# Transposes from the gather buffer, five PSUM products and four native pairs per tile in a recommender kernel

### What is the reference?

```python
e = jnp.stack([tbl_0[ids[:, 0]], ..., tbl_47[ids[:, 47]]], axis=1)   # 512 x 48 x 32
x0 = xk = jnp.transpose(e, (0, 2, 1))                                # b k f
for i, (W, b) in enumerate(((W0, b0), (W1, b1))):
    cross = jnp.einsum('bkf,bkg->bkfg', x0, xk).reshape(B, K, F * xk.shape[2])
    z = jax.nn.relu(jnp.einsum('bkc,cd->bkd', cross, W) + b)         # 128 columns
    if i != 1:
        xk, direct = jnp.split(z, 2, axis=2)                         # 64 and 64
    else:
        direct = z
    results.append(direct)
z = jnp.concatenate(results, axis=2).sum(axis=1)
h = jnp.concatenate([z, dense_ctx], axis=1)
h = jnp.maximum(h @ W_top1 + b_top1, 0.0)
h = jnp.maximum(h @ W_top2 + b_top2, 0.0)
y = h @ W_top3
```

### Which lines change?

`grouped`, `sums0`, `sums1` and `finish` go. A gather takes rows of 32 samples, four groups of 12 features on the partitions, into one of three buffers; two transposes of 128 x 96 per tile take them out of it, and ScalarE's copy reorders. The order of numbers and samples in a tile changes with it, so the ReLUs of what is summed write with a stride, and the first layer's ReLU becomes two instructions. `x_dram` is saved in pieces of 64 numbers. The doubled rows for the mix chunk come from a DRAM copy of their own. The kinds of the pairs become 8 P, 5 D and 4 N (before: 8, 4 and 5) in another order. The top weights get memory of their own and are loaded at tile 4.

```diff
-KIND = "PNPDPNPDPNDPNPDNP"
+KIND = "PDPNPDPNDPNDPPDNP"
...
-PARTS = [4, 4, 2, 2]
...
+PART = 32
+QUARTERS = P // PART
+GATHERS = F // QUARTERS
+PARTS = B // PART
+KT = COLS // PART
+HALF = KT // 2
+XROWS = GATHERS * HALF
+GATHER_BUFS = 3
...
-START_RIGHT = {0: (0, 2), 1: (0, 4), 2: (0, 5), 3: (0, 5), 4: (1, 4), 5: (1, 4), 6: (1, 8), 7: (1, 8)}
+START_RIGHT = {0: (0, 5), 1: (0, 5), 2: (0, 5), 3: (0, 5), 4: (1, 4), 5: (1, 4), 6: (1, 8), 7: (1, 8)}
...
-START_RELU0 = (1, 2)
+START_RELU0 = (0, 5)
...
-    done = [min(len(todo), 2 * x if x < 2 else 7 * x - 5 if x < 14 else 93 + 25 * (x - 14) // 4) for x in (s, s + 1)]
+    done = [min(len(todo), 2 * x if x < 2 else 6 * x + 2) for x in (s, s + 1)]
...
-        grouped = sb("grouped", [P, 2, F // 2, K], F32)
-        rows = sb("rows", [P, F, ROW_BLOCKS * K], F32)
+        rows = sb("rows", [P, GATHER_BUFS, GATHERS, K], F32)
...
+        def save_x(queue, t):
+            queue.dma_start(x_dram[t % LEFTS].rearrange("(q j) (k c) -> (j k) q c", q=QUARTERS, k=HALF),
+                            x_sb[:].rearrange("p q h s -> p q (h s)")).then_inc(x_saved, 16)
+        def double_x(queue, t):
+            src = x_dram[t % LEFTS].rearrange("(b v) c -> b v c", v=V)[:, U:, :]
+            queue.dma_start(x_mix[t % LEFTS], src.unsqueeze(1).broadcast_to([NBX, 2, U, COLS])) \
+                .then_inc(x_doubled, 16)
...
-                        put_rows(sp, n, range(PARTS[PART_LIST[n][0]]))
...
             def transpose(t):
-                n, ns, kt, k0 = tile_place(t)
-                m, p = PART_LIST[n]
-                if PARTS[m] > 1:
-                    pe.wait_ge(rows_in[n], 16 * PARTS[m])
-                else:
-                    pe.wait_ge(gathered[n], 16 * gathers_in(n))
+                pe.wait_ge(gathered[t // 2], 16 * GATHERS)
...
-                for k in range(kt):
-                    last = nc.tensor.transpose(right[0:F, ROWS_BANK, k::kt],
-                                               rows[here, :, m % ROW_BLOCKS * K + k0 + k], ident[here, here])
+                flat = rows[:, t // 2 % GATHER_BUFS].rearrange("p j k -> p (j k)")
+                for h in range(2):
+                    last = nc.tensor.transpose(right[0:XROWS, ROWS_BANK, h * P:(h + 1) * P],
+                                               flat[:, t % 2 * 2 + h::K // HALF], ident[:])
...
             def relu0(t):
                 act.wait_ge(contracted, max(DONE[t, j] for j in range(NP0)))
                 if t >= 2:
+                    act.wait_ge(y_saved, 16 * (t - 1))
+                nc.scalar.activation(y[0:HID, t % 2, :], acc0[0:HID, :], ACT.Relu, bias=bias0[0:HID]) \
+                    .then_inc(y_ready, 1)
+                if t >= 2:
                     act.wait_ge(summed0, t // 2)
-                    act.wait_ge(y_saved, 16 * (t - 1))
-                nc.scalar.activation(y[:, t % 2, :], acc0[:], ACT.Relu, bias=bias0[:]).then_inc(y_ready, 1)
+                nc.scalar.activation(by_sample(y[HID:P, t % 2, :]), by_k(acc0[HID:P, :]), ACT.Relu,
+                                     bias=bias0[HID:P]).then_inc(y_direct, 1)
...
-                nc.scalar.activation(z[:, t % 2, :], acc1[:], ACT.Relu, bias=bias1[:]).then_inc(z_ready, 1)
+                nc.scalar.activation(by_sample(z[:, t % 2, :]), by_k(acc1[:]), ACT.Relu, bias=bias1[:]) \
+                    .then_inc(z_ready, 1)
```

More of the change, by code:

```diff
@@ L22 @@
 TILES = B * K // COLS
-TPB = TILES // NBLK
 U, V = 8, 16
@@ L53 @@
 SLOTS = NA + 1
-ROW_BLOCKS = 2
-PARTS = [4, 4, 2, 2]
-PART_LIST = [(m, p) for m in range(NBLK) for p in range(PARTS[m])]
-PART_NO = {x: n for n, x in enumerate(PART_LIST)}
-FIRST_TILE = [m * TPB + p * (TPB // PARTS[m]) for m, p in PART_LIST]
+PART = 32
[6 more added lines that the diff above has]
+GATHER_BUFS = 3
 GATHERED_FIRST = 2
@@ L96, in relu0_place @@
     return START_RELU0 if t == 0 else (t, ACT_RELU0)
[L99 to L107, removed]
-    m, p = PART_LIST[n]
[L110 to L117, removed]
 def gathers_of_step(s):
-    todo = [(n, j) for n in range(GATHERED_FIRST, len(PART_LIST)) for j in range(gathers_in(n))]
-    done = [min(len(todo), 2 * x if x < 2 else 7 * x - 5 if x < 14 else 93 + 25 * (x - 14) // 4) for x in (s, s + 1)]
+    todo = [(n, j) for n in range(GATHERED_FIRST, PARTS) for j in range(GATHERS)]
+    done = [min(len(todo), 2 * x if x < 2 else 6 * x + 2) for x in (s, s + 1)]
     return todo[done[0]:done[1]]
@@ L160 @@
 DONE = contraction_counts()
-PARTS_TO_FINISH = sum(1 for m, _ in PART_LIST if PARTS[m] < 4)
-PARTIAL = min(m for m in range(NBLK) if PARTS[m] < 4) * TPB // 2
-PARTIAL_SAMPLES = P // 2
 def build(nc, ids, bases, dense, table, w0_plain, w0_split, w1_plain, w1_split, b0, b1, wt1, bt1, wt2, bt2, wt3,
@@ L184, in build @@
         factors = sb("factors", [P, 2 * NP0], F32)
-        idx = sb("idx", [P, IDX_AT[-1]], I32)
-        idx_base = sb("idx_base", [P, IDX_AT[-1]], I32)
-        grouped = sb("grouped", [P, 2, F // 2, K], F32)
-        rows = sb("rows", [P, F, ROW_BLOCKS * K], F32)
+        idx = sb("idx", [P, PARTS * GATHERS], I32)
+        idx_base = sb("idx_base", [P, PARTS * GATHERS], I32)
+        rows = sb("rows", [P, GATHER_BUFS, GATHERS, K], F32)
         ident = sb("ident", [P, P], F32)
-        x_full = sb("x_full", [F, COLS], F32)
+        x_sb = sb("x_sb", [XROWS, QUARTERS, 2, PART], F32)
         left = sb("left", [P, LEFTS * SLOTS, COLS], F32)
@@ L210, in build @@
         h_in = sb("h_in", [P, 2, B], F32)
-        rows_flat = rows[:].rearrange("p f k -> p (f k)")
-        top1 = rows_flat[:, 0:2 * N1].rearrange("p (c n) -> p c n", c=2)
-        top2 = rows_flat[:, 2 * N1:2 * N1 + N1 // P * N2].rearrange("p (n c) -> p n c", c=N2)
+        top1 = sb("top1", [P, 2, N1], F32)
+        top2 = sb("top2", [P, N1 // P, N2], F32)
         h1 = left[:, 0:N1 // P, :]
@@ L232, in build @@
         idx_ready = sem("idx_ready")
-        gathered = [sem(f"gathered{n}") for n in range(len(PART_LIST))]
-        rows_in = [sem(f"rows_in{n}") for n in range(len(PART_LIST))]
+        gathered = [sem(f"gathered{n}") for n in range(PARTS)]
         x_stored = sem("x_stored")
         x_saved = sem("x_saved")
[L237 to L240, removed]
+        left_two = [sem(f"left_two{n}") for n in range(2)]
+        left_four = [sem(f"left_four{n}") for n in range(2)]
+        left_mix = [sem(f"left_mix{n}") for n in range(2)]
+        x_doubled = sem("x_doubled")
         landed = [sem(f"landed{g}") for g in range(NG)]
@@ L264, in build @@
         y_ready = sem("y_ready")
+        y_direct = sem("y_direct")
         y_saved = sem("y_saved")
@@ L268, in build @@
         summed1 = sem("summed1")
-        h_ready = sem("h_ready")
         top_mm = sem("top_mm")
@@ L274, in build @@
         block = ctx.enter_context(nc.Block())
-        x_dram = nc.dram_tensor("x_dram", (LEFTS, NBX, V + SHIFTS - 1, COLS), F32, kind="Internal").ap()
+        x_dram = nc.dram_tensor("x_dram", (LEFTS, F, COLS), F32, kind="Internal").ap()
+        x_mix = nc.dram_tensor("x_mix", (LEFTS, NBX, 2, U, COLS), F32, kind="Internal").ap()
         y_dram = nc.dram_tensor("y_dram", (2, HID, COLS), F32, kind="Internal").ap()
[L279 to L286, removed]
+        def save_x(queue, t):
[5 more added lines that the diff above has]
+                .then_inc(x_doubled, 16)
         def put_left(queue, t, a):
-            b, half = divmod(a, V // U)
             queue.dma_start(left[:, t % LEFTS * SLOTS + 1 + a, :],
-                            x_dram[t % LEFTS, b, U * half:U * (half + 1), :].unsqueeze(0).broadcast_to([V, U, COLS])) \
-                .then_inc(left_two if a < 2 else left_four, 16)
+                            x_dram[t % LEFTS, U * a:U * (a + 1), :].unsqueeze(0).broadcast_to([V, U, COLS])) \
+                .then_inc((left_two if a < 2 else left_four)[t % 2], 16)
         def put_left_mix(queue, t, b):
@@ L296, in put_left_mix @@
             queue.dma_start(left[n * b:n * (b + 1), t % LEFTS * SLOTS + MIX, :],
-                            x_dram[t % LEFTS, b, U:V, :].unsqueeze(1).broadcast_to([U, SHIFTS, COLS])) \
-                .then_inc(left_mix, 16)
+                            x_dram[t % LEFTS, V * b + U:V * (b + 1), :].unsqueeze(1).broadcast_to([U, SHIFTS, COLS])) \
+                .then_inc(left_mix[t % 2], 16)
         def put_right_x(queue, t, g):
+            b = RIGHT[g][1]
             queue.dma_start(right_sb[:, g, :],
-                            x_dram[t % LEFTS, RIGHT[g][1], 0:V, :].unsqueeze(1).broadcast_to([V, U, COLS])) \
+                            x_dram[t % LEFTS, V * b:V * (b + 1), :].unsqueeze(1).broadcast_to([V, U, COLS])) \
                 .then_inc(landed[g], 16)
         def put_right_mix(queue, t, b):
-            n, src = U * SHIFTS, x_dram[t % LEFTS, b, U:V, :]
-            queue.dma_start(right_sb[n * b:n * (b + 1), RIGHT.index(("x", "mix")), :],
+            n, src, g = U * SHIFTS, x_mix[t % LEFTS, b], RIGHT.index(("x", "mix"))
```

(157 more changed lines are left out.)

5 lines of the change are left out of this document (removed).

### What does the profiler show before the change?

The page is one execution under the profiler, slowest core; times in us unless marked ns, Lnnn a source line. Parts: engine busy times, 40 slices in busy tenths (PEclk is TensorE's granted clock), DMA queues, the critical chain, the costliest instruction groups (busy, mean ns, idle before and its releaser), DMA issues.

```text
span 988.2 us, 10809 instructions
## 1 busy us (share of the span) xinstructions
PE 882.4 (89%) x3368; PEld 598.8 (61%) x3368; DVE 820.8 (83%) x723; ACT 572.2 (58%) x746; POOL 799.4 (81%) x455
## 2 busy tenths in 40 slices
PE   0059969899898989989799999999899989999998
PEld 0036646566665766766566656666566666766664
DVE  4227859889797998969799996999899998999991
ACT  1134636557564756756466655667477656766652
POOL 6357859889898888979799997999899967777761
PEclk9989979899998999989899998999999999999999
DMA  4556654665665566555566675666556676556120
GB/s 135 136 128 158 185 143 123 154 171 156 148 155 130 138 167 170 159 147 148 116 152 173 172 182 133 160 164 163 137 140 167 173 181 169 158 157 157 45 71 7
DMA packets 107580, 144.01 MB, mean 146 GB/s; under 512 B 38737, under 2 KB 42065, under 8 KB 107170
## 3 DMA queue, kind: packets, MB, share of 16 engines
q1 hardware_dynamic: 100002, 139.02, 53.8%
q0 software_dynamic: 6144, 3.16, 2.4%
q10 hardware_dynamic: 1376, 1.15, 0.5%
HBM read 132.79 MB, written 8.13 MB: 143 GB/s over the span
## 4 chain that ended last, share of the span: by engine, by line
PE 73%; DMA 13%; SPq 9%; issue 2%; POOL 2%; ACT 1%; DVE 1%; POOLq 0%; ACTq 0%
PE acc L485 22%; PE acc L496 16%; PE acc L497 15%; PE acc L507 15%; DMA rows<-grouped 5%; DMA y_dram<-y 4%; SPq L313 3%; PE right L465 3%; SPq L284 2%; DMA x_dram<-x_full 2%; POOL grouped L415 1%; SPq L290 1%; DMA right_sb<-x_dram 1%; SPq L296 1%; SPq L301 1%
## 5 line engine op out<-in xcount | busy, mean ns | idle before, releaser
L423 POOL TENSOR_TENSOR prod_lo<-prod,prod_hi 128x1024 fp32r<-128x1024 f32 x256 | 611.4, 2399 | 131.2 <-ACT prod_hi L723 128.4
L652 DVE TENSOR_TENSOR prod<-right,left 128x1024 f32<-128x1024 f32 x416 | 491.5, 1218 | 126.3 <-issue 44.5
L496 PE MATMUL acc<-prod_hi,w_hi 128*128 128x512 f32 x768 | 314.6, 410 | 28.9 <-ACT prod_hi L723 20.0
L485 PE MATMUL acc<-prod,w_full 128*128 128x512 f32 x640 | 308.4, 605 | 0.8 <-ACT z L736 0.8
L497 PE MATMUL acc<-prod_hi,w_lo 128*128 128x512 f32 x768 | 308.9, 402 | 0.0
L507 PE MATMUL acc<-prod_lo,w_hi 128*128 128x512 f32 x768 | 306.5, 481 | 1.2 <-POOL prod_lo L423 1.1
L723 ACT CAST prod_hi<-prod 128x1024 fp32r<-128x1024 f32 x256 | 268.1, 1048 | 56.6 <-DVE prod L652 56.3
L415 POOL DMA_INDIRECT grouped<-in_tables,idx x192 | 186.8, 973 | 36.0 <-issue 30.8
L507 PEld LDWEIGHTS acc<-prod_lo,w_hi 128*128 128x128 f32 x768 | 146.9, 192 | 97.5 <-issue 73.3
L496 PEld LDWEIGHTS acc<-prod_hi,w_hi 128*128 128x128 f32 x768 | 148.8, 194 | 67.6 <-issue 21.1
L485 PEld LDWEIGHTS acc<-prod,w_full 128*128 128x128 f32 x640 | 124.2, 194 | 94.8 <-issue 80.0
(11 more groups left out here) (39 smaller groups left out, 78.8 us busy)
## 6 DMA issues: line engine op xcount, KB each, us to landing
left<-x_dram SPq DMA_DIRECT2D x189, 256.0 KB
right_sb<-y_dram SPq DMA_DIRECT2D x128, 256.0 KB, 3.8
right_sb<-x_dram SPq DMA_DIRECT2D x95, 256.0 KB, 3.8
left<-x_dram SPq DMA_DIRECT2D x96, 80.0 KB
right_sb<-x_dram SPq DMA_DIRECT2D x96, 80.0 KB
y_dram<-y SPq DMA_DIRECT2D x32, 128.0 KB, 2.8
grouped<-in_tables,idx POOLq DMA_INDIRECT x192, 3.9
x_dram<-x_full SPq DMA_DIRECT2D x32, 96.0 KB
```

The costliest lines, as they stand in the source:

```text
L423: nc.gpsimd.tensor_tensor(prod_lo[:, n % SPLIT_RING], prod[:, RING_NO[s, j] % RING], prod_hi[:, n % SPLIT_RING].bitcast(F32), ALU.subtract) \
L485: last = nc.tensor.matmul(acc, w_full[:, 2 * n + e, :], prod[:, RING_NO[s, j] % RING, e, :], start=(j in (0, NP0) and e == 0), stop=(final ...
L496: nc.tensor.matmul(acc, w_hi[:, 2 * w + e, :], hi, start=(j in (0, NP0) and e == 0), stop=False)
L652: nc.vector.tensor_tensor(prod[:, n % RING], r, two, ALU.mult).then_inc(multiplied, 1)
```

### What were the times without the change?

| what | value |
|---|---|
| median of 3 runs | 989.53 us (983.92 to 990.1) |
| profiled execution: own time, span | 989.99 us, 988.2 us |
| TensorE busy, mean granted clock | 882.4 us (89%), 0.964 |
| VectorE busy | 820.8 us (83%) |
| GpSimd busy | 799.4 us (81%) |
| ScalarE busy | 572.2 us (58%) |
| DMA engines, of the span | 53.8% in the main queue |
| TensorE idle until rows came from `grouped` | 65.8 us in 12 waits, the longest 21.8 us |
| chain of waits by engine | PE 73%, DMA 13%, SPq 9% |

### Did it help?

The edit saved 5.3% of the run time.

The changed kernel takes 933.81 us (933.24 to 934.45, 4 runs); the kernel before, timed beside it, 986.72 us. The ratio is 0.9469, with a 95% interval of 0.9418 to 0.952. The profiled execution after took 933.66 us with a span of 931.9 us.

A forecast was written before the change was run, and what follows sets the result against it. The prediction took TensorE's chain of waits, with stalls on the copy out of `grouped`, to bound the kernel. Savings of 43 and 13 us in the tiles and 8 us at the ends, 64 of 989.5 us, gave 924 us, range 898 to 952.

The forecast's parts named there:

- The stalls go: Between start and end, TensorE's waits of 5 to 6 us for rows copied out of `grouped` should disappear.
- Three engines within a microsecond: Per tile TensorE needs about 25.3 us, VectorE 25.8, GpSimd 25.0 plus issue time, so TensorE's gain is not fully collected.
- the conversion of one native pair: In each tile on TensorE, one native pair of 1.72 us becomes a split pair of 1.44 us at most.
- A tile of 26.4 us: Expected time per tile after the change, against 29.1 us before and later about 27.2 us.
- pipelined, one takes 1.12 us, so 25.8 us per tile: VectorE's need per tile: 23 operations instead of 22, each 216.32 / 193 = 1.12 us.
- the allowance: Unitemised margin per tile, between engine needs of 25.3 us (TensorE) and 25.8 us (VectorE) and the expected 26.4 us.
- The sum: Whole kernel: 43 us and 13 us from the tiles plus 8 us from the ends, 64 of 989.5 us saved.
- 16 old tiles of 29.1 us and 16 of 27.2: The old kernel's 32 tiles by halves; reaching 26.4 us each was to save 43 us and 13 us.
- The two ends: Allowance of 8 us: one hop through `grouped` less at the start, top weights loaded early at the end.
- The way to the other side: Three full engines stop one another until every tile takes 29 us; kernel about 1,005 us; chance of slower 0.04.

### Why was the prediction right, and where it was off?

The kernel became faster by 53 us (986.72 to 933.81) mainly because TensorE no longer waits for the copy of gathered rows. The copy stood in SyncE's queue behind the wait for a ReLU, a save and four spreads. With only its place in the queue moved, the old kernel took 941.7 us instead of 983.0: 41.2 us from this wait and the half clock behind it. All that the change has besides its new kinds, above all direct transposes, an even six gathers per tile and the new start, brought 75.8 us (907.2 us with the old kinds put back). The new kinds, in which VectorE has a fifth pair whose low half it subtracts (kind D) and TensorE four native float32 pairs for five, then took 26.6 us of that away. The pieces are counted from 983.0 us and leave 49.2; the old kernel took 986.7 us beside the changed one, which is where 53 comes from.

**The stalls go: right.** The prediction saw that the wait for the copy, which made every second and later every fourth tile 5 to 6 us longer, was what stopped TensorE between the start and the end, and that it would go. It did not name the half clock, which is part of these 5 to 6 us: behind a wait of 3.2 us the granted clock was 0.50 for some microseconds, and a product took 0.43 us for 0.23.

**Three engines within a microsecond, so TensorE's gain can't be collected: right in kind, but it is a cost and not only a limit.** The prediction took the conversion of one native pair as a small relief for TensorE that VectorE would partly swallow. TensorE no longer set the pace (3% of the chain of waits). With four D products GpSimd does, at 25.98 us per tile and without a gap while it gathers; with five, VectorE does, at 26.73. Two runs tell that it is VectorE's own time and not the round through ScalarE: one D product made native again gave 908.0 us, and the sums cut short, with all five kept, 909.8.

**A tile of 26.4 us: near, but from a term that was mis-sized.** The prediction gave VectorE 23 operations of 1.12 us, 25.8 us, GpSimd 25.0 us plus its issue time, and added an allowance for engines that hold one another up. The 31 tiles took 26.59 us on average, 26.73 where VectorE is full. The step that failed is "pipelined, one takes 1.12 us, so 25.8 us per tile". A mean over a window in which VectorE was not full hid two things. Starts that follow without a wait are 1.13 us apart, 23 x 1.13 = 26.0 us. And where a product into the PSUM buffer stands right behind the subtraction that frees it, it starts 1.31 us after it, 0.18 us later than others; with five such products in 17 positions that happens three times per tile, 0.55 us. With 0.1 to 0.2 us around the sums that is the measured 26.73. So VectorE alone fills the tile, and the allowance, which was not worked out, covers the missing 0.9 us only in part; that 26.4 came so close is partly luck. The late starts are read from the timeline; no run changed the order so as to remove them alone. Timeline of VectorE in the changed kernel (start, length, instruction):

```profile
415.64 1.22 DVE L590 TENSOR_TENSOR prod<-right,left 128x1024 f32<-128x1024 f32 x1
...
419.28 1.22 DVE L595 TENSOR_TENSOR prod_lo<-pprod,prod_hi 128x1024 fp32r<-128x1024 f32 x1
420.59 1.23 DVE L581 TENSOR_TENSOR pprod<-right,left 128x1024 f32<-128x1024 f32 x1
...
434.58 1.22 DVE L590 TENSOR_TENSOR prod<-right,left 128x1024 f32<-128x1024 f32 x1
435.71 1.22 DVE L581 TENSOR_TENSOR pprod<-right,left 128x1024 f32<-128x1024 f32 x1
```

From 419.28 to 420.59 is the late start, from 434.58 to 435.71 the usual one.

**The sum.** The tiles were to give 56 us: 16 old tiles of 29.1 us and 16 of 27.2, all to become 26.4. Counted from the first to the last ReLU of the first layer, they gave 40.1. Of the 16 us that are missing, 8 lie in the size of the old tiles and 6 in the new one (26.59 for 26.4, over 31 tiles); the rest is that 31 intervals were measured and 32 forecast. The old tiles were put at 28.15 us on average and took 27.89: up to the ReLU at 529.47 us, the seventeenth, they took 28.7 us each, behind it 27.0.

```profile
529.47 0.69 ACT L730 ACTIVATE y<-acc,bias 128x512 f32<-128x512 f32 x1 [1.27 <-PE acc L507]
```

The two ends were to give 8 us and gave 16.2, all at the start, where the first ReLU comes at 53.4 us for 69.6. But 6.6 us of this is only the earlier place of that ReLU: with the old place put back it came at 60.0 us, while the second ReLU came 1.0 us later and the end 3.3. Counted with that mark, the start gave 9.6 us and the tiles 46.0. So the ends were sized about right, the 9.6 us of the start were not taken apart, and the middle was overrated. Last, 989.5 - 64 is 925.5 and not 924. Together the forecast was 10 us too low.

**The way to the other side.** The prediction's way to a slower kernel, full engines that stop one another until a tile takes 29 us, was a real danger (its sum comes to about 1,010 us, 989.5 + 28.8 less the 8 of the ends, and not to 1,005): in the old kernel, with its stalls kept, the new kinds alone made it slower, 1019.5 us for 983.0, and VectorE's subtractions waited 73.0 us for ScalarE instead of 9.0. In the changed kernel, without the stalls, this wait is 0.7 us:

```profile
L595 DVE TENSOR_TENSOR prod_lo<-pprod,prod_hi 128x1024 fp32r<-128x1024 f32 x160 | 194.4, 1215 | 0.7 <-ACT prod_hi L655 0.7
```

From the old kernel with its copy moved (941.7 us) to the change with the old kinds (907.2 us) are 34.6 us. By the first and last ReLU, 17.2 of them lie in the start, 16.1 in the tiles (25.78 for 26.30 us each) and 1.5 at the end. The trace with the copy moved shows where most of the 16.1 come from: the old kernel gathers seven times per tile in thirteen of its first fourteen tiles, and with eight subtractions and seven gathers GpSimd needs 27.12 us; from 225.77 to 442.65 us eight tiles take 27.11 us each there. With six gathers it needs 25.98, so these eight tiles are worth 9 us. No run changed the number of gathers alone. What stays open is the rest of the 16.1, in which the shorter transposes lie, and the 17.2 us of the start.

### What carries over to other kernels?

When one stall is all that keeps a pacing engine from running through, look at what stands ahead of the late transfer in its queue; moving one issue can be worth most of a rewrite (here 41.2 us). Before work is moved off the engine that paces today, count what the receiving engine will need per round by start-to-start times and not by window means, and what the next engine needs: here GpSimd's 25.98 us per tile left nothing to be won by relieving TensorE, and the 23rd VectorE operation took the lead. Changes made together should be priced apart, since a 76 us gain can hide a 27 us loss.

### What did the runs show of the hardware?

In the changed kernel a VectorE product that waits for the subtraction directly ahead of it starts 0.18 us later than one without that wait (1.31 against 1.13 us from start to start, 128 x 1024 float32). The Trainium skill ("VectorE: DVE Perf Modes", The DRAIN you can't avoid) says of eight copies that a semaphore after each one costs nothing extra; for a wait on the operation just ahead the trace differs, and the measurement decides.

ScalarE's ReLU of 128 x 512 from PSUM took 691 ns with contiguous output and 1,169 ns when it wrote with a stride of 16 numbers, as the changed kernel does twice per tile:

```profile
L678 ACT ACTIVATE z<-acc,bias 128x512 f32<-128x512 f32 x32 | 37.4, 1169 | 17.6 <-PE acc L465 17.6
```

No cost of it is seen here: ScalarE is 70% busy and holds 1% of the chain of waits.
